# Softmax diagonals picked by GpSimd and summed by ScalarE, and two more sequences' probabilities turned by way of DRAM

## The edit

The diagonals: GpSimd multiplies the two diagonal blocks with the identity (`pick_diagonal`), ScalarE sums each row of the product with an activation and its accumulator (`sum_diagonal`), and GpSimd multiplies the sums with the inverse of the softmax sums (in `add_diagonal`). VectorE is left with the reciprocal. The probabilities of sequences 1 and 2 are added to those turned by VectorE and DRAM (`TURNED`), so that TensorE turns those of 0 and 7 only. One of the warm-up matmuls is moved behind the first half of the first layer, and the fixed orders of all engines are written anew. With `SYNC_PARTS` at 4, SyncE still issues all parts of a turned block, and the new functions `keep_late_blocks` and `keep_late_probs` of ScalarE are not called.

```diff
-WARM_UP = 10
+WARM_UP = 9
-DIAG_LOADED = False
+DIAG_SUMMED = True
+SYNC_PARTS = 4
-TURNED = [(1, 4), (1, 5), (1, 6), (1, 7), (2, 0), (2, 1), (3, 3), (3, 4), (2, 2), (2, 3), (3, 5), (2, 4), (3, 6)]
+TURNED = [(1, 4), (1, 5), (1, 6), (1, 7), (3, 1), (2, 0), (3, 2), (3, 3), (2, 1), (3, 4), (2, 2), (2, 3), (3, 5), (2, 4), (3, 6)]
...
             def add_diagonal(job):
                 a, n, b, c = job[0] - FFN_SLOTS, job[1], job[2], attn_copy(job)
                 pool.wait_ge(diag_weight_ready[a], n + 1)
-                if DIAG_LOADED:
-                    pool.wait_ge(shifted[c], SHIFTED * (b // ATTN_COPIES + 1))
+                if DIAG_SUMMED:
+                    pool.wait_ge(diag_summed, T * (b + 1))
                     nc.gpsimd.tensor_tensor(diag_weight[c][:], prob_diag[c][:], prob_inv[c][:], ALU.mult).then_inc(own_step, 1)
...
+            def pick_diagonal(job):
+                a, n, b, c = job[0] - FFN_SLOTS, job[1], job[2], attn_copy(job)
+                pool.wait_ge(probs_ready[a], T * (n + 1))
+                if n > 0:
+
+                    pool.wait_ge(diag_summed, T * (b - ATTN_SLOTS + 1))
+                nc.gpsimd.tensor_tensor(diag_block[a][:], prob[c][:, 0:3:2], ident[:].unsqueeze(1).to_broadcast([P, T, P]),
+                                        ALU.mult).then_inc(diag_picked, 1)
...
+            def sum_diagonal(job):
+                a, n, c = job[0] - FFN_SLOTS, job[1], attn_copy(job)
+                act.wait_ge(diag_picked, job[2] + 1)
+                for i in range(T):
+                    nc.scalar.activation(diag_terms[a][:, i], diag_block[a][:, i], ACT.Identity,
+                                         accum_out=prob_diag[c][:, i:i + 1]).then_inc(diag_summed, 1)
...
             def softmax_weights(job):
                 a, n, c = job[0] - FFN_SLOTS, job[1], attn_copy(job)
                 dve.wait_ge(probs_ready[a], T * (n + 1))
-                if DIAG_LOADED:
+                if DIAG_SUMMED:
                     nc.vector.reciprocal(prob_inv[c][:], prob_sum[c][:]).then_inc(diag_weight_ready[a], 1)
                     return
```

Of the new order, SyncE's queue around the new transfers:

```diff
             load_turned(ffn1(7))
-            load_neighbours(attn(1))
+            keep_probs(attn(1))
             keep_values(attn(2))
+            load_probs(attn(1))
             load_neighbours(attn(2))
+            keep_blocks(ffn2(0))
+            keep_probs(attn(2))
             keep_values(attn(3))
-            keep_blocks(ffn2(0))
+            load_probs(attn(2))
+            load_turned(ffn2(0))
             load_neighbours(attn(3))
```

More of the change, by code:

```diff
@@ L156, in macaron_kernel @@
         prob_t = copies("prob_t", [P, 3, P], F32, ATTN_COPIES)
+        diag_terms = copies("diag_terms", [P, T, P], F32, ATTN_SLOTS if DIAG_SUMMED else 0)
         diag_block = copies("diag_block", [P, T, P], F32, ATTN_SLOTS)
@@ L343, in keep_blocks @@
                     sp.wait_ge(blocks_moved[i % TURN_SEMS], 80 * (i // TURN_SEMS))
-                for q in range(Q):
+                for q in range(SYNC_PARTS):
                     part = slice(R * q, R * q + R)
@@ L447, in _ @@
             load_probs(attn(4))
+            load_neighbours(attn(5))
+            load_turned(ffn2(2))
             keep_blocks(ffn2(3))
-            load_turned(ffn2(2))
-            load_neighbours(attn(5))
-            keep_values(attn(6))
             load_turned(ffn2(3))
             keep_probs(attn(5))
+            keep_values(attn(6))
+            load_probs(attn(5))
             load_neighbours(attn(6))
-            load_probs(attn(5))
-            store(ffn2(0))
[L457 to L462, removed]
+            keep_blocks(ffn2(4))
+            keep_values(attn(7))
+            store(ffn2(1))
+            load_turned(ffn2(4))
+            load_neighbours(attn(7))
+            keep_probs(attn(6))
+            store(ffn2(0))
             load_probs(attn(6))
+            store(ffn2(3))
             store(ffn2(2))
-            store(ffn2(3))
+            store(ffn2(5))
+            store(ffn2(6))
             store(ffn2(4))
-            store(ffn2(6))
-            store(ffn2(5))
             store(ffn2(7))
@@ L596, in _ @@
             conv_values(attn(0))
+            split_lo_turned(ffn1(5))
+            add_diagonal(attn(0))
+            pick_diagonal(attn(1))
             rstd_shift(attn(3))
             split_lo_turned(ffn1(6))
-            add_diagonal(attn(0))
+            rstd_shift(ffn2(0))
             conv_values(attn(1))
-            rstd_shift(ffn2(0))
+            split_lo_turned(ffn1(7))
             add_diagonal(attn(1))
-            split_lo_turned(ffn1(7))
+            pick_diagonal(attn(2))
             rstd_shift(attn(4))
+            conv_values(attn(2))
             rstd_shift(ffn2(1))
-            conv_values(attn(2))
+            pick_diagonal(attn(3))
             add_diagonal(attn(2))
@@ L626, in _ @@
             split_lo_turned(ffn2(4))
+            pick_diagonal(attn(6))
+            conv_values(attn(7))
+            pick_diagonal(attn(7))
             add_diagonal(attn(6))
-            conv_values(attn(7))
+            add_diagonal(attn(7))
             rstd_shift(ffn2(6))
-            add_diagonal(attn(7))
             rstd_shift(ffn2(7))
@@ L690, in softmax_exp, with keep_late_blocks, keep_late_probs @@
                                          scale=-1.0, accum_out=prob_sum[c][:, i:i + 1]).then_inc(probs_ready[a], 1)
+            def sum_diagonal(job):
[4 more added lines that the diff above has]
+                                         accum_out=prob_diag[c][:, i:i + 1]).then_inc(diag_summed, 1)
+            def keep_late_blocks(job):
+                i = turn_number(job)
+                act.wait_ge(turn_done, i + 1)
+                if i >= TURN_SEMS:
+                    act.wait_ge(blocks_moved[i % TURN_SEMS], 80 * (i // TURN_SEMS))
+                for q in range(SYNC_PARTS, Q):
+                    nc.scalar.dma_start(turned_blocks[i, :, q].rearrange("(b r) k -> r b k", r=R),
+                                        turned[ffn_copy(job)][R * q:R * q + R].rearrange("r b t j -> r b (t j)")).then_inc(blocks_moved[i % TURN_SEMS], 16)
+            def keep_late_probs(job):
+                i = prob_turn(job[2])
+                act.wait_ge(turn_done, i + 1)
+                if i >= TURN_SEMS:
+                    act.wait_ge(blocks_moved[i % TURN_SEMS], 80 * (i // TURN_SEMS))
+                for q in range(SYNC_PARTS, Q):
+                    nc.scalar.dma_start(turned_probs[job[2], :, :, q].rearrange("(b r) m j -> r m b j", r=R),
+                                        prob_turned[attn_copy(job)][R * q:R * q + R]).then_inc(blocks_moved[i % TURN_SEMS], 16)
             def copy_prob_t(job):
@@ L736, in _ @@
             make_w1_block(0)
+            sign_w0()
             h1_hi_half(ffn1(0), 0)
+            split_hi_xt(ffn1(1))
             h1_hi_half(ffn1(0), 1)
-            split_hi_xt(ffn1(1))
-            sign_w0()
+            h1_hi_half(ffn1(1), 0)
+            h1_hi_half(ffn1(1), 1)
+            h2_hi_half(ffn1(0), 0)
+            h2_hi_half(ffn1(0), 1)
             shift_projections()
-            h1_hi_half(ffn1(1), 0)
-            h2_hi_half(ffn1(0), 0)
-            h1_hi_half(ffn1(1), 1)
+            split_hi_xt(ffn1(2))
@@ L745, in _ @@
+            ln_apply(ffn1(4))
+            h1_hi_half(ffn1(2), 0)
+            split_hi_xt(ffn1(3))
+            h1_hi_half(ffn1(2), 1)
             copy_mix()
-            split_hi_xt(ffn1(2))
-            h2_hi_half(ffn1(0), 1)
             h2_hi_half(ffn1(1), 0)
[L749 to L752, removed]
+            ln_apply(attn(0))
+            h1_hi_half(ffn1(3), 0)
             h2_hi_half(ffn1(1), 1)
+            h2_hi_half(ffn1(2), 0)
@@ L754, in _ @@
+            copy_xt(attn(0))
             ln_apply(ffn1(5))
-            h1_hi_half(ffn1(3), 0)
-            ln_apply(attn(0))
-            h1_hi_half(ffn1(3), 1)
[L758 to L763, removed]
+            h2_hi_half(ffn1(2), 1)
+            copy_v(attn(0))
+            ln_apply(ffn1(6))
+            copy_mixed(attn(0))
+            split_hi_xt(ffn1(4))
@@ L773, in _ @@
             copy_v(attn(1))
             copy_mixed(attn(1))
-            ln_apply(attn(2))
-            softmax_exp(attn(0))
+            sum_diagonal(attn(0))
+            copy_prob_t(attn(0))
+            h1_hi_half(ffn1(4), 1)
+            softmax_exp(attn(1))
+            split_hi_xt(ffn1(6))
+            copy_xt(attn(2))
             h1_hi_half(ffn1(5), 0)
+            sum_diagonal(attn(1))
             h2_hi_half(ffn1(4), 0)
-            split_hi_xt(ffn1(6))
+            copy_v(attn(2))
@@ L801, in _ @@
+            h1_hi_half(ffn1(7), 1)
+            h2_hi_half(ffn1(6), 0)
+            copy_v(attn(4))
+            split_hi_xt(ffn2(0))
             ln_apply(ffn2(1))
-            h2_hi_half(ffn1(6), 0)
-            copy_prob_t(attn(2))
-            softmax_exp(attn(3))
             h2_hi_half(ffn1(6), 1)
[L806 to L809, removed]
+            copy_mixed(attn(4))
```

(122 more changed lines are left out.)

320 lines of the change are left out of this document (150 added, 170 removed).

## What the kernel has to compute

```python
def ffn(x):                        # weights are +1 or -1 by the booleans k0, k1, k2
    h = jnp.concatenate([x, -x], axis=-1)
    h = jax.nn.relu(s0 * conn_dense(k0, h)) * 2      # 256 -> 512
    h = jax.nn.relu(s1 * conn_dense(k1, h)) * 2      # 512 -> 512
    return s2 * conn_dense(k2, h)                    # 512 -> 128

def attn(x):
    q, k, v = jnp.split(x @ W_qkv + b_qkv, 3, axis=-1)
    scores = jnp.einsum('bid,bjd->bij', q, k) * (1.0 / np.sqrt(d))
    A = jax.nn.softmax(jnp.where(mask, scores, -jnp.inf), axis=-1)     # causal
    C = w0 * v_prev + w1 * v + w2 * v_next           # v of the row above, here, below
    out = jnp.einsum('bij,bjc->bic', A, C)
    diagA = jnp.diagonal(A, axis1=1, axis2=2)
    return out - diagA[:, :, None] * (w2 * v_next)

x = x + 0.5 * ffn(layernorm(x))
x = x + attn(layernorm(x))
x = x + 0.5 * ffn(layernorm(x))
```

## Where the time went without the edit

| what | value |
|---|---|
| time, median of 3 runs | 120.22 us (119.84 to 120.36) |
| the profiled execution | 120.76 us, span 119.0 us |
| TensorE busy | 114.3 us, 96% of the span |
| VectorE busy | 94.6 us, 80% |
| ScalarE busy | 78.0 us, 66% |
| GpSimd busy | 78.5 us, 66% |
| chain that ended last | PE 77%, SyncE's queue 7%, DMA 5%, DVE 4%, issue 2%, ACT 1% |

### One profiled run, no edit

How to read it: one execution, slowest core, us unless ns; L and a number is a source line. 1 busy time by engine, 2 the same in 40 slices (tenths; PEclk the granted TensorE clock), 3 DMA queues, 4 the chain that set the end, 5 groups by cost and what they waited for, 6 DMA issues and landing times.

```text
span 119.0 us, 3094 instructions
## 1 busy us (share of the span) xinstructions
PE 114.3 (96%) x1088; PEld 100.7 (85%) x1088; DVE 94.6 (80%) x312; ACT 78.0 (66%) x193; POOL 78.5 (66%) x168
## 2 busy tenths in 40 slices
PE   6999899999999999999999999999899999999991
PEld 2459789898998999889989999999789999898890
DVE  1969999977697999888899799698595895956762
ACT  4168677769689786996569586686365666745420
POOL 4189445563889998899798899889969945400000
PEclk9999999999999999999999999999999999999999
DMA  2891010243345302552463445757563110001004
GB/s 83 237 240 17 0 50 24 44 88 95 89 82 142 94 0 73 136 143 37 65 163 97 72 91 137 207 107 201 133 131 82 49 45 0 6 10 40 0 0 132
DMA packets 25863, 10.24 MB, mean 86 GB/s; under 512 B 13160, under 2 KB 25720, under 8 KB 25848
## 3 DMA queue, kind: packets, MB, share of 16 engines
q1 hardware_dynamic: 25848, 10.05, 34.9%
HBM read 5.97 MB, written 4.07 MB: 84 GB/s over the span
## 4 chain that ended last, share of the span: by engine, by line
PE 77%; SPq 7%; DMA 5%; DVE 4%; issue 2%; ACT 1%; DVEq 0%
PE ps_ffn L1282 15%; PE ps_ffn L1281 15%; PE ps_attn L1364 5%; PE ps_attn L1282 4%; PE ps_attn L1281 4%; PE ps_attn L1358 4%; PE ps_ffn L1293 4%; PE ps_ffn L1294 4%; DMA prob_t<-turned_probs 4%; PE ps_ffn L1248 3%; PE ps_ffn L1247 3%; SPq L352 3%; PE ps_attn L1340 2%; PE ps_attn L1332 2%; PE ps_attn L1323 2%
## 5 line engine op out<-in xcount | busy, mean ns | idle before, releaser
L1282 PE MATMUL ps_ffn<-h_lo,w 128*128 128x256 f16 x192 | 43.2, 273 | 0.0
L1281 PE MATMUL ps_ffn<-h_hi,w 128*128 128x256 f16 x192 | 43.2, 272 | 0.0
L1282 PEld LDWEIGHTS ps_ffn<-h_lo,w 128*128 128x128 f16 x192 | 18.8, 98 | 2.6
L1281 PEld LDWEIGHTS ps_ffn<-h_hi,w 128*128 128x128 f16 x192 | 18.8, 98 | 2.2
L654 ACT ACTIVATE h_hi<-ps_ffn 128x512 f16<-128x512 f32 x24 | 14.2, 593 | 8.4 <-PE ps_ffn L1282 8.4
L648 ACT ACTIVATE h_hi<-ps_ffn 128x512 f16<-128x512 f32 x26 | 15.2, 598 | 5.9 <-PE ps_ffn L1248 5.7
L936 DVE SCALAR_TENSOR_TENSOR h_lo<-ps_ffn,h_hi 128x512 f16<-128x512 f32 x26 | 17.4, 680 | 1.5 <-ACT h_hi L648 1.4
L943 DVE SCALAR_TENSOR_TENSOR h_lo<-ps_ffn,h_hi 128x512 f16<-128x512 f32 x24 | 15.9, 673 | 1.4 <-ACT h_hi L654 1.4
L512 POOL TENSOR_TENSOR ln_rstd<-ln_var,neg_half 128x2 f32<-128x2 f32 x20 | 14.0, 700 | 1.7
L1294 PE MATMUL ps_ffn<-w,h_lo 128*128 128x128 f16 x104 | 13.0, 219 | 0.0
L1293 PE MATMUL ps_ffn<-w,h_hi 128*128 128x128 f16 x104 | 13.0, 219 | 0.0
(11 more groups left out here) (125 smaller groups left out, 282.0 us busy)
## 6 DMA issues: line engine op xcount, KB each, us to landing
turned_blocks<-turned SPq DMA_DIRECT2D x36, 32.0 KB, 1.6
xt_rows<-turned_blocks SPq DMA_DIRECT2D x9, 128.0 KB, 2.3
neighbours<-v_rows SPq DMA_DIRECT2D x8, 128.0 KB, 2.1
v_above<-neighbours SPq DMA_DIRECT2D x8, 128.0 KB, 2.2
v_below<-neighbours SPq DMA_DIRECT2D x8, 128.0 KB, 2.3
out_y<-x_sb SPq DMA_DIRECT2D x7, 128.0 KB, 1.8
turned_probs<-prob_turned SPq DMA_DIRECT2D x16, 48.0 KB, 2.1
prob_t<-turned_probs SPq DMA_DIRECT2D x4, 192.0 KB, 2.6
```

Source lines behind the costliest of these rows:

```text
L1281: nc.tensor.matmul(dst, w, h1_hi[c][:, j], start=(j == 0), stop=False)
L1282: last = nc.tensor.matmul(dst, w, h1_lo[c][:, j], start=False, stop=(j == FB - 1))
```

## Timing with the edit

Change in run time: +2.5%.

The changed kernel takes 123.21 us (median of 4 runs, 122.72 to 124.22) against 120.29 us for the kernel before: 1.025 times as long, 95% interval 1.020 to 1.030. The profiled execution took 122.75 us with a span of 120.9 us, against 120.76 and 119.0 us before, so the two traces that are compared here lie 2.0 us apart, and the medians 2.9 us.

What follows compares the result with a forecast made beforehand. The prediction took TensorE to bound the kernel: 120.2 us less 0.66 us for two removed sets of transposes, all else counted as zero, gave 119.5 us, range 118.6 to 121.2 us.

Steps and rivals of the forecast that it cites:

- TensorE bounds the kernel: TensorE's rows are unbroken from 20 to 80 us; time is about its stream, fixed start and tail, few waits.
- The removed transposes: TensorE's probability transposes for sequences 1 and 2 go, 0.33 us per set, making its stream 0.66 us shorter.
- The new order may heal the wait for sequence 5's probabilities or bring waits earlier; counted as zero: SyncE's queue: sequence 5's probabilities landed after 4.31 us, TensorE already waiting; healing or earlier waits counted as zero.
- The strongest other side: GpSimd, near full from 30 to 90 us, falls about 2 us behind; near 121.5 us; slower by over 0.5%: 0.29.
- ScalarE has room for 9.4 us more: ScalarE, busy 7.57 of 10 us, takes sixteen accumulating activations, about 9.4 us, and loses two copies.
- VectorE's relief doesn't matter, as it isn't the limit: VectorE loses sixteen reductions, 5.8 us, and small products, gains two 128x384 transposes; not the limit, so no time counted.
- The queue's ten more issues counted as zero: SyncE's queue gets ten more issues; their effect on the time was counted as zero.

## Looking back

### Why the prediction was wrong

**The main cause of the measured outcome is the new fixed orders.** In them TensorE's inputs come late more often. Its work ahead of sequence 5's attention became some 2.4 us shorter (1.74 us of matmuls moved behind that step, 0.66 us of transposes gone), and yet it began the step at 84.12 us, after 83.92 us before: it lost some 2.6 us more on the way. Behind the step the profile lists no wait of TensorE, before or after, and there it has 1.74 us more to do. The 2.6 us that it lost, less the 0.66 us that it was spared, make the 2.0 us between the two traces. The number that shows that it is the orders and not the work moved to GpSimd: with picks, sums and the whole diagonal term taken out of the changed kernel, GpSimd's busy time fell from 84.4 to 67.3 us, below the 78.5 us of the kernel before, and the kernel still took 122.77 us, 1.021 times the kernel before (interval 1.013 to 1.029). That is 2.5 of the 2.9 us. The transfers for two more sequences are not it either: with the picks left out, giving those sequences back to TensorE raised the time from 122.2 to 124.2 us, with no wait of TensorE at the transposes put back. So the orders are what is left when the rest is taken out piece by piece; a kernel with the new orders and all the work of the kernel before was not run.

- *TensorE bounds the kernel, and the time is its stream plus a fixed start, a fixed tail and few waits.* This was half right. The removed transposes shortened the stream by 0.66 us as forecast, 0.33 us for each of two sets. But the waits are not few by themselves: from the first matmuls on, the waits that the profile lists for TensorE add up to 0.8 us before and 1.7 us after, and from 60 to 70 us its weight loads fell from 9.06 to 7.47 us of busy time. TensorE's stream was near full before because its order fitted the arrival of its inputs, not because it alone set the time.
- *The new order may heal the wait for sequence 5's probabilities or bring waits earlier; counted as zero.* This is the step that failed. The order was the largest term, 2.5 us of loss. The wait that the prediction named did heal: before, sequence 5's probabilities took 4.31 us to land and came at 83.79 us, and after the change they came at 82.5 us. But GpSimd's products for the same step, done at 82.54 us before, now came at 84.07 us, and TensorE had lost time for other inputs on the way. In the trace with the whole diagonal term left out, the step is held by another chain: from VectorE's transpose for sequence 4 at 63.7 us through issues of SyncE until 74.0 us and two transfers of turned rows to 77.7 us, and then through GpSimd's order to 84.2 us.
- *The strongest other side: GpSimd falls behind, and the time ends near 121.5 us.* The mechanism is real. Eight extra products and eight small ones, put into the kernel before with nobody waiting for them, cost 3.4 us (1.028 times, interval 1.022 to 1.034), and in the changed kernel GpSimd runs without a wait from 31.0 to 84.1 us. Yet it isn't what decides in the new orders: without the picks alone the time was 122.2 us. Two chains of nearly the same length end at the same step, GpSimd's own row of work and the one through SyncE's queue, and taking one away leaves the other (84.12 us with both, 84.17 us without the diagonal term). The price was also set too low, 1.3 us over the time before where 3.4 us were measured in the old orders.
- *ScalarE has room for 9.4 us more.* Right: it got 8.0 us, and without the sums the kernel took 122.9 us against 123.2.
- *VectorE's relief doesn't matter, as it isn't the limit.* Wrong in the new orders: with the diagonals put back on VectorE there, the kernel took 124.6 us, 1.4 us more, and TensorE waited 1.3 us for VectorE's low halves.
- *The queue's ten more issues counted as zero.* Right for the issues, as the kernel without them and without the picks still took 124.2 us, but the way through DRAM has a length of its own: in the old orders, turning the probabilities of sequence 1 that way took 7.0 us from VectorE's transpose to the landing, and with sequences 1 and 2 turned so the kernel took 130.2 us.

What stays open: which lines of the new orders would have to move. The kernel with `layer2_half(ffn2(2), 0)` of TensorE back ahead of sequence 5's attention, and with GpSimd's products for sequence 5 ahead of the turned rows of sequence 3, was not run, and the traces don't promise much of these two places by themselves: TensorE stood idle for only 0.33 us right before the step (0.7 us without the diagonal term), so putting 1.74 us of work ahead of it, or an earlier input there, could win about that much, by an estimate from these waits. The 2.6 us are lost at several places ahead of it. Moving one other place, the low half of sequence 1 ahead of a pick, changed nothing (123.1 us). Differences of half a microsecond between runs in the new orders are within their scatter, so whether GpSimd's extra work costs the last 0.4 us there isn't settled.

### What to carry to other kernels

Where every engine follows a fixed order, look for the last step at which the busiest engine waits for an input, note when that input comes and how much of the engine's work is behind it: a change that shortens the work ahead of that step, or moves work from ahead of it to behind it, doesn't end earlier unless the step begins earlier too. Then compare how long the engine waits at the step itself: where that is little, as here with 0.33 us, the time was lost at earlier inputs, and an earlier last input alone gives little back. An engine that is 66% busy over the span, as GpSimd was before, may be 89% busy in the middle (53.4 of 60 us), where it counts; try the added work in the old kernel by itself before the orders are built around it. When one chain is taken away and the step stays where it was, look for a second chain that ends there.

### What the runs showed of the hardware

The way through DRAM is mostly latency: of the 7.0 us measured in the old orders, 4.4 us are the two landings. Their time hardly goes by size: 32 KB landed after 1.7 us, 48 KB after 2.1 us and 192 KB after 2.6 us (medians after the change). The Trainium skill, "DMA: Bandwidth & Descriptors", section "🔬 Latency and other measured facts", speaks of a fixed cost of about 2 us for a DMA; these landings agree with it, the smallest a little below.

The wait in the old orders also cost clock. In the kernel that turned sequences 1 and 2 by way of DRAM in the old orders, TensorE was nearly idle from 46.0 to 49.2 us and from 60.0 to 63.7 us. Its windows (us, PE busy, granted clock, DMA share, GB/s):

```profile
46.00:49.20 3.20, 0.17 (x2) 1.00 0.59 158
49.20:50.20 1.00, 0.92 (x8) 1.00 0.74 214
50.20:52.00 1.80, 1.80 (x11) 0.51 0.10 28
...
60.00:63.70 3.70, 0.17 (x4) 1.00 0.70 186
63.70:65.00 1.30, 1.26 (x6) 0.57 0.36 58
65.00:68.00 3.00, 3.00 (x27) 0.62 0.53 101
```

The granted clock fell to 0.51 behind the first idle stretch and to 0.57 behind the second, near the lower level of 1.2 GHz, and was back at 1.00, the level of 2.4 GHz, from 54 us and from 68 us on. At the lower level the 128x256 matmuls followed each other at 0.21 us instead of 0.11 us, so part of the 10 us that this kernel lost is work at half the rate and not waiting. None of the other profiled executions shows it: with single waits of about 1 us at most behind the start, their mean granted clock was 0.999 or 1.0.

A small surprise was the price of small work on GpSimd: the power of 128x2 values in `ln_rstd` takes 700 ns there, almost as long as the pick of 128x256 values with its 728 ns, where a product of 128x2 values takes 195 ns.
